# Output weights of a mixture of experts: split during the attention, loaded in split form by expert, with another order at the hand-over

## The chip, the cores and the metric

The kernel runs on one core of a Trainium2 chip. The metric is the device time of one execution in microseconds. A core has the engines TensorE (PE; its weight loads are PEld), VectorE (DVE), ScalarE (ACT), GpSimd (POOL) and SyncE (SP), each with a queue that it works through in order, and 16 DMA engines that the queues of SP and POOL feed.

## What is computed

A tower with one layer over 32 sequences of 128 tokens, 192 channels wide, in float32:

```
h = layernorm(emb + (graph @ emb) @ dense_w + dense_b) * gamma + beta
h = h + attention(layernorm(h))    # 12 heads of 64, a band of 65 keys, softmax with zeros outside
x2 = layernorm(h)
logits = x2 @ Wr                   # 8 experts
top 2 experts of each token, softmax over the two logits
h = h + sum over the 2 of weight * (gelu(x2 @ Wi[e].T + bi[e]) @ Wo[e].T + bo[e])   # 768 hidden
```

With these inputs the router sends nearly all tokens to two of the experts (31 and 32 tiles of 128 rows, 2 for a third one, worked out from the reference's inputs).

## The kernel before

**Precision.** The products of attention and experts are made from pairs: a weight w is kept as a high part (a copy rounded to float32r) and a low part (w minus the high part), which stand side by side. An output weight Wo[e] is 128x1152 raw and 128x2304 in this wide form.

**Attention** (`attention_part`). One loop over s = 0 to 29 (`LOOP`) pipelines the 32 elements, two to a pair. For element s, TensorE makes the scores in two halves, ScalarE copies them to `score`, SyncE writes them to DRAM (`write_scores`, L277: shear<-score) and reads the band back skewed (`read_band`, L286: prob<-shear); VectorE takes the maximum (L888), GpSimd subtracts it (L464), ScalarE makes the exponentials, VectorE normalises (L897 to L907), and TensorE turns the probabilities and weighs and projects the values (L1219, L1234, L1242). Then come the residual (L917), the second layernorm whose reciprocal deviation GpSimd makes (`rstd2_`, L474 and L476), `norm2`, the turned rows (`turn_x2`), and the router's logits (L1261, `take_logits`). Elements 30 and 31 are finished by an order written out by hand behind the loop.

**Routing.** Per batch of pairs (`BATCHES`), VectorE picks the two best experts (`choose`, its last step is_any at L966), TensorE ranks the tokens by expert (`rank`, L1270 and L1272), VectorE turns ranks into slot positions (`place`), and GpSimd writes (token, weight) into the table `slots` in DRAM by indirect DMAs, two for each element (`scatter`, L484). Batch 3 holds elements 22 to 25, batch 4 elements 26 to 29, batch 5 the last two. When all ranks are known, VectorE makes a plan of 20 dependent steps (L1116 to L1135): which expert owns which of 71 tiles, and at which row of `slots` a tile begins (`row_of`).

**Weights of the experts.** In the loop the input weights are loaded in 16 parts (`load_raw`), split (`high_raw` on ScalarE, `low_raw` on GpSimd, L469) and stored to DRAM in split form, `w_up` (`store_split`). The output weights are loaded raw, straight into the low halves of `w_out`, at the hand-over (`load_out`); ScalarE copies the high halves (`out_high`), VectorE subtracts (`out_low`, L1001 and L1610). `w_out` and `w_in_all` lie on memory of the attention, so these loads wait for its last users.

**Experts** (`expert_part`). SyncE waits for the plan and for the landing of all scatters (`fetched`), then reads each tile's rows of `slots` (`load_pair`, L1468) and loads the input weights of experts 1 to 7 in between (`load_up`). GpSimd gathers a tile's token rows (`gather`, L1510; six ahead of the adds) and adds finished rows into the output by an indirect DMA with accumulation (`add`, L1522). An add waits for the one two tiles before it, the first ones and those at a change of expert for the one just before. TensorE turns the rows (L1638, L1639), makes the hidden layer (L1653, 10 products), turns it (L1665, 6) and makes the output (L1676, 12), two tiles ahead with the rows.

## Time and profile before

| | us |
|---|---|
| median of 3 runs | 901.29 (899.75 to 901.68) |
| the profiled execution | 899.94 |
| its span | 897.9 |
| TensorE busy | 796.5 (89%) |
| VectorE, ScalarE, GpSimd busy | 561.3, 436.5, 479.6 |
| share of the chain that ended last: PE, DVE, DMA, POOL, issue | 68%, 11%, 7%, 6%, 6% |

The span runs from the first to the last instruction of the profiled execution; 2.04 us of its time lie outside. A chain of waits is followed back from the last instruction, at each step to what released it. A row of a timeline gives the start, the duration, the engine, line and operation, what it writes and reads with sizes, and in brackets how long the engine idled before it and what released it. A row of windows gives the busy time of PE, PEld, DVE, ACT and POOL in a stretch, then TensorE's granted clock (1.00 is 2.4 GHz), the busy share of the DMA engines and their GB/s.

### The profile page before, as it was taken

How to read it: one execution, taken by the hardware profiler on the slowest of the kernel's cores; microseconds unless marked ns; L12 is line 12 of the kernel's file. 1: busy time of each engine (PE TensorE's matmuls, PEld its weight loads, DVE VectorE, ACT ScalarE, POOL GpSimd, SP SyncE). 2: the span in 40 equal slices, each digit the busy share in tenths (PEclk: the TensorE clock that was granted, in tenths of full speed). 3: DMA queues.
4: the chain of work that ended last, by engine and by line, in shares of the span. 5: the costliest groups of instructions: out<-in, count | busy, mean ns of one | idle time of the engine just before them, and what ended most of it. 6: DMA issues, size and time to landing. Idle time of an engine off the chain costs nothing.

```text
span 897.9 us, 19640 instructions
## 1 busy us (share of the span) xinstructions
PE 796.5 (89%) x6264; PEld 737.0 (82%) x6264; DVE 561.3 (63%) x1435; ACT 436.5 (49%) x873; POOL 479.6 (53%) x466
## 2 busy tenths in 40 slices
PE   1387999999999999999999851699999999999995
...
GB/s 202 44 51 138 143 130 162 151 144 117 148 169 122 162 121 171 139 136 117 139 104 165 143 199 142 185 176 244 62 56 51 53 52 53 54 56 53 37 16 0
DMA packets 167097, 103.40 MB, mean 115 GB/s; under 512 B 76650, under 2 KB 154668, under 8 KB 167002
## 3 DMA queue, kind: packets, MB, share of 16 engines
...
q14 instruction: 39, 0.32, 0.2%
...
## 4 chain that ended last, share of the span: by engine, by line
PE 68%; DVE 11%; DMA 7%; POOL 6%; issue 6%; ACT 1%; SPq 1%; POOLq 0%; DVEq 0%; ACTq 0%
PE ps_h L1653 13%; PE ps_y L1676 13%; PE ps_r L1185 9%; PE ps_o L1242 5%; PE ps_hT L1665 5%; PE ps_r L1193 5%; PE ps_s L1209 4%; PE ps_o L1234 4%; PE ps_r L1219 3%; POOL slots L484 2%; DMA prob<-shear 2%; PE ps_m L1164 2%; PE ps_m L1156 2%; DMA w_dense<-in_dense_b 1%; DMA ffn_x<-x_rows,ffn_pair 1%
## 5 line engine op out<-in xcount | busy, mean ns | idle before, releaser
L1522 POOL DMA_INDIRECT out_rows<-ffn_yw,ffn_pair x71 | 112.0, 1578 | 117.3 <-DMA out_rows<-ffn_yw,ffn_pair 66.4
L1653 PE MATMUL ps_h<-w_in_all,ffn_xT 128*128 (+1 forms) x710 | 144.4, 349 | 0.5 <-issue 0.5
L1653 PEld LDWEIGHTS ps_h<-w_in_all,ffn_xT 128*128 128x128 f32 (+1 forms) x710 | 114.7, 191 | 17.9 <-issue 0.9
L1596 DVE TENSOR_TENSOR ffn_y_part<-ps_y,ffn_out_b 128x192 f32<-128x192 f32 x71 | 25.4, 357 | 132.1 <-PE ps_y L1676 132.1
L1560 ACT ACTIVATE ffn_hT_hi<-ps_hT 128x512 fp32r<-128x512 f32 (+1 forms) x142 | 61.9, 488 | 84.4 <-PE ps_hT L1665 84.4
L464 POOL TENSOR_TENSOR prob<-prob,band_max 128x780 f32<-128x780 f32 x32 | 48.9, 1530 | 91.3 <-DVE band_max L892 91.2
L1552 ACT ACTIVATE ffn_h<-ps_h 128x768 f32<-128x768 f32 x71 | 57.7, 812 | 80.3 <-PE ps_h L1653 79.1
L1676 PE MATMUL ps_y<-w_out,ffn_hT_hi 128*128 x426 | 93.0, 354 | 0.7 <-ACT ffn_hT_hi L1560 0.7
L1510 POOL DMA_INDIRECT ffn_x<-x_rows,ffn_pair x71 | 77.4, 1090 | 27.1 <-issue 20.7
L585 ACT ACTIVATE score<-ps_s 128x1024 f32<-128x1024 f32 x64 | 51.9, 812 | 81.1 <-PE ps_s L1209 81.1
L484 POOL DMA_INDIRECT slots<-entry,pos x64 | 65.7, 1027 | 18.6 <-issue 18.1
L1193 PE MATMUL ps_r<-w_v,xT 128*128 128x384 f32 (+1 forms) x320 | 73.9, 361 | 1.0 <-DVE probT L810 0.9
L1589 DVE TENSOR_TENSOR ffn_hT_lo<-ps_hT,ffn_hT_hi 128x512 fp32r<-128x512 f32 (+1 forms) x142 | 72.6, 553 | 3.2 <-ACT ffn_hT_hi L1560 1.1
L1185 PE MATMUL ps_r<-xT,w_q 128*128 128x256 f32 (+1 forms) x480 | 72.4, 299 | 2.0 <-DVE xT L871 2.0
L1676 PEld LDWEIGHTS ps_y<-w_out,ffn_hT_hi 128*128 128x128 f32 x426 | 72.1, 189 | 1.0 <-issue 0.9
L1242 PE MATMUL ps_o<-w_o,oT 128*128 128x192 f32 x384 | 69.1, 330 | 2.7 <-ACT oT L585 2.7
L1185 PE MATMUL ps_r<-xT,w_k 128*128 128x256 f32 (+1 forms) x480 | 68.6, 291 | 1.2 <-ACT v L585 1.2
L1219 PE MATMUL ps_r<-ident,prob 128*128 128x128 f32 x384 | 59.5, 282 | 9.6 <-DVE prob L907 6.4
L1185 PEld LDWEIGHTS ps_r<-xT,w_q 128*128 128x128 f32 (+1 forms) x480 | 63.3, 198 | 4.7 <-issue 4.7
L1242 PEld LDWEIGHTS ps_o<-w_o,oT 128*128 128x128 f32 x384 | 61.7, 190 | 3.3 <-ACT oT L585 3.3
L1185 PEld LDWEIGHTS ps_r<-xT,w_k 128*128 128x128 f32 (+1 forms) x480 | 62.3, 194 | 2.0 <-ACT v L585 1.5
L1676 PE MATMUL ps_y<-w_out,ffn_hT_lo 128*128 x426 | 60.2, 277 | 0.0
...
## 6 DMA issues: line engine op xcount, KB each, us to landing
...
```

The lines of the kernel that those rows point to most:

```text
L484: pool.indirect_dma_start(slots, bass.IndirectOffsetOnAxis(ap=pos[:, c, n:n + 1], axis=0), entry[:, c, n, :], None).then_inc(scattered, 16)
L1185: mm = pe.matmul(bank[:, h * 2 * S:(h + 1) * 2 * S], w_split[m][0:n, cw, c0:c0 + P], xT[p % 3][0:n, cx, :], start=i == 0, stop=i == len(TE ...
L1193: mm = pe.matmul(bank[:, 0:A // 2], xT[p % 3][0:k, cx, j * S:(j + 1) * S], w_v[0:k, cw, half * (A // 2):(half + 1) * (A // 2)], start=i == ...
L1219: mm = pe.transpose(bank[:, (h % 4) * S:(h % 4 + 1) * S], prob[:, t % 3, h], ident[:])
L1242: mm = pe.matmul(ps_attn, oT[:, c, :], w_o[:, c, :], start=c == 0, stop=c == AC - 1)
L1510: pool.indirect_dma_start(x[k][:], None, x2_rows, bass.IndirectOffsetOnAxis(ap=token(t), axis=0), bounds_check=T - 1, oob_is_err=False).th ...
L1522: pool.indirect_dma_start(out, bass.IndirectOffsetOnAxis(ap=token(t), axis=0), yw[t % 3][:], None, bounds_check=T - 1, oob_is_err=False, c ...
L1552: act.activation(h[t % 2][:], ps_h[t % 2][:, 0:F], ACT.Gelu).then_inc(gelu_done, 1)
L1560: act.activation(hT_hi[:, c0:c1, :], ps_hT[:, c0 * P:c1 * P].rearrange("p (c s) -> p c s", s=P), ACT.Copy).then_inc(hT_high, 1)
L1589: dve.tensor_tensor(hT_lo[:, c0:c1, :], ps_hT[:, c0 * P:c1 * P].rearrange("p (c s) -> p c s", s=P), hT_hi[:, c0:c1, :].bitcast(f32), ALU.s ...
L1653: mm = pe.matmul(ps_h[t % 2][:, c0:c1], xT[k][0:n, cx, :], w_in[0:n, bass.ds(e, 1), cw, c0:c1].rearrange("p o f -> p (o f)"), start=i == 0 ...
L1676: mm = pe.matmul(ps_y[:, 0:n], hT[:, c, :], w_out[:, bass.ds(e, 1), c, 0:n].rearrange("p o n -> p (o n)"), start=c == 0 and hT is hT_hi, s ...
```

## The change

The output weights take the way of the input weights. In iterations 0, 4, ... 28 of the loop one expert's raw output weights are loaded (`load_down`, behind the band's read); an iteration later ScalarE copies the high part (`high_down`), another one later GpSimd subtracts (`low_down`), and in the third both are stored to a new DRAM tensor `w_down` (`store_down`, behind the stores of the input weights), in rows of 192 floats. The last expert's subtraction and store stand behind the loop. `out_high` and `out_low` are gone. Experts 0 and 1 get their wide output weights (1152 KB each) and input weights at the hand-over; experts 2 to 7 get both in the expert stage, one expert at a time, behind the reads of 28 tiles' rows and then of 8 more each.

At the hand-over SyncE issues both last score writes and band reads ahead of the stores and of the last input weights; the split of these moves behind the exponentials of element 31 (ScalarE) and behind its subtraction (GpSimd). GpSimd scatters elements 22 to 25 ahead of the last reciprocal deviation (before: 22 to 24). On VectorE the placement of batch 3 is done in one go ahead of the residual of element 28, the logits of pair 13 are taken ahead of the maximum of element 30, and the placement of batch 4 goes ahead of the last residual; TensorE ranks batch 4 ahead of the last output product. The plan takes 16 steps: the running sum over the experts is one product with a triangular mask and one reduction, and the rows come after 12 steps, of which the mask is made ahead.

```diff
+OUT_AT = {4 * e: e for e in range(NE)}
-PLAN_OPS = 20
+ROW_OPS, PLAN_OPS = 12, 16
...
+            def load_down(e):
+                if e:
+                    sp.wait_ge(down_out, 32 * e)
+                sp.dma_start(down_raw[:], dram["wout"][e].rearrange("(c p) n -> p c n", p=P)).then_inc(down_in, 16)
+
+            def store_down(e):
+                sp.wait_ge(down_lo_done, e + 1)
+                sp.dma_start(w_down[e, :, :, 0:D], down_hi[:].bitcast(f32)).then_inc(down_out, 16)
+                sp.dma_start(w_down[e, :, :, D:2 * D], down_raw[:]).then_inc(down_out, 16)
+
             def load_out(e):
-                if e == 0:
-                    sp.wait_ge(band_in[(B - 1) % 3], 16 * ((B - 1) // 3 + 1))
-                    for j in range(6):
-                        product_done(sp, ("qk", NP - 1, j))
-                    sp.wait_ge(x_lo, 2 * NP)
-                    sp.wait_ge(kept, NP)
-                    sp.wait_ge(score_mm, 2 * B)
-                    for n in (B - 4, B - 3):
-                        for half in range(2):
-                            product_done(sp, ("v", n, half))
-                sp.dma_start(w_out[:, e, :, D:2 * D].bitcast(f32), dram["wout"][e].rearrange("(c p) n -> p c n", p=P)
-                             ).then_inc(out_raw[e], 16)
+                for j in range(6):
+                    product_done(sp, ("qk", NP - 1, j))
+                sp.wait_ge(x_lo, 2 * NP)
+                sp.wait_ge(kept, NP)
+                sp.wait_ge(down_out, 32 * (e + 1))
+                sp.dma_start(w_out[:, e].bitcast(f32), w_down[e]).then_inc(weights_in[e], 16)
...
+                    if s in OUT_AT:
+                        load_down(OUT_AT[s])
...
+                    if s - 3 in OUT_AT:
+                        store_down(OUT_AT[s - 3])
             write_scores(B - 2)
-            store_h2(NP - 3)
-            load_raw(RAW_AT[B - 2])
-            store_x2(NP - 3)
             write_scores(B - 1)
             read_band(B - 2)
             read_band(B - 1)
-            store_split(RAW_AT[B - 2])
+            store_h2(NP - 3)
+            store_x2(NP - 3)
+            load_raw(RAW_AT[B - 2])
+            store_down(NE - 1)
             load_out(0)
-            load_up(0)
             load_out(1)
             store_h2(NP - 2)
             store_x2(NP - 2)
-            load_out(2)
-            load_out(3)
+            store_split(RAW_AT[B - 2])
+            load_up(0)
+            load_up(1)
             store_h2(NP - 1)
             store_x2(NP - 1)
-            for e in range(4, NE):
-                load_out(e)
             for k in range(2):
                 sp.wait_ge(out_done[k], 16 * NP // 2)
                 sp.wait_ge(x2_out[k], 32 * NP // 2)
+            sp.wait_ge(down_out, 32 * NE)
...
+
+            def low_down(e):
+                pool.wait_ge(down_hi_done, e + 1)
+                pool.tensor_tensor(down_raw[:], down_raw[:], down_hi[:].bitcast(f32), ALU.subtract).then_inc(down_lo_done, 1)
...
+                    if s - 2 in OUT_AT:
+                        low_down(OUT_AT[s - 2])
...
             rstd2_(NP - 3)
             subtract_max(B - 3)
-            for n in range(20, 22):
+            low_down(NE - 1)
+            for n in range(20, 23):
                 scatter(n)
             subtract_max(B - 2)
-            low_raw(RAW_AT[B - 2])
+            scatter(23)
             rstd2_(NP - 2)
             subtract_max(B - 1)
-            for n in range(22, 25):
+            low_raw(RAW_AT[B - 2])
+            for n in range(24, 26):
                 scatter(n)
             rstd2_(NP - 1)
-            for n in range(25, B):
+            for n in range(26, B):
                 scatter(n)
             pool.wait_ge(scattered, 16 * 2 * B)
...
-            def out_high(e):
-                act.wait_ge(out_raw[e], 16)
-                copy(w_out[:, e, :, 0:D], w_out[:, e, :, D:2 * D].bitcast(f32)).then_inc(out_hi, 1)
+            def high_down(e):
+                act.wait_ge(down_in, 16 * (e + 1))
+                copy(down_hi[:], down_raw[:]).then_inc(down_hi_done, 1)
...
+                if s - 1 in OUT_AT:
+                    high_down(OUT_AT[s - 1])
...
             o_t(B - 4, 1)
-            high_raw(RAW_AT[B - 2])
...
             exps(B - 1)
+            high_raw(RAW_AT[B - 2])
             o_t(B - 2, 0)
             o_t(B - 2, 1)
             x2_t(NP - 2)
@@ -797,13 +821,8 @@
             o_t(B - 1, 0)
             o_t(B - 1, 1)
             exp_gap(IN_STEPS)
-            out_high(0)
             x2_t(NP - 1)
-            for e in range(1, 4):
-                out_high(e)
             exp_gap(IN_STEPS + 1)
-            for e in range(4, NE):
-                out_high(e)
...
-            def out_low(e):
-                dve.wait_ge(out_hi, e + 1)
-                dve.tensor_tensor(w_out[:, e, :, D:2 * D], w_out[:, e, :, D:2 * D].bitcast(f32),
-                                  w_out[:, e, :, 0:D].bitcast(f32), ALU.subtract).then_inc(out_split, 1)
...
+            planned = [0]
+
+            def step_of(ins):
...
+            step_of(dve.tensor_tensor(upper[:], expert_no[:].unsqueeze(2).broadcast_to([P, NE, NE]),
+                                      expert_no[:].unsqueeze(1).broadcast_to([P, NE, NE]), ALU.is_ge))
             maximum(B - 3)
             turned(B - 4, 1)
             norm2(NP - 3)
             normalise(B - 3)
             values(B - 2, 0)
-            place(IN_STEPS - 1, True, False)
+            place(IN_STEPS - 1, True, True)
             residual2(B - 4)
             values(B - 1, 0)
             turned(B - 3, 1)
+            take_logits(NP - 3)
             maximum(B - 2)
-            place(IN_STEPS - 1, False, True)
-            take_logits(NP - 3)
             residual2(B - 3)
             normalise(B - 2)
             maximum(B - 1)
@@ -1094,43 +1119,30 @@
             take_logits(NP - 2)
             turned(B - 1, 1)
             choose(IN_STEPS)
+            place(IN_STEPS, True, True)
             residual2(B - 1)
-            place(IN_STEPS, True, True)
             norm2(NP - 1)
-            out_low(0)
             take_logits(NP - 1)
             choose(IN_STEPS + 1)
             place(IN_STEPS + 1, True, True)
...
             step_of(dve.tensor_reduce(tiles[:], over[:], AX.X, ALU.add))
-            step_of(dve.tensor_copy(upto[0][:], tiles[:]))
-            for i in range(3):
-                d = 1 << i
-                step_of(dve.tensor_copy(upto[i + 1][:, 0:d], upto[i][:, 0:d]))
-                step_of(dve.tensor_tensor(upto[i + 1][:, d:NE], upto[i][:, d:NE], upto[i][:, 0:NE - d], ALU.add))
+            step_of(dve.tensor_tensor(spread[:], upper[:], tiles[:].unsqueeze(1).broadcast_to([P, NE, NE]), ALU.mult))
+            step_of(dve.tensor_reduce(upto[:], spread[:], AX.X, ALU.add))
             step_of(dve.tensor_scalar(jump[:], tiles[:], float(-P), float(REGION), ALU.mult, ALU.add))
             step_of(dve.tensor_tensor(passed[:], tile_no[:].unsqueeze(2).broadcast_to([P, TILES, NE]),
-                                      per_expert(upto[3]), ALU.is_ge))
-            step_of(dve.tensor_reduce(owner[:], passed[:], AX.X, ALU.add))
-            step_of(dve.tensor_scalar(expert_of[:], owner[:], float(NE - 1), None, ALU.min))
+                                      per_expert(upto), ALU.is_ge))
...
             step_of(dve.tensor_scalar(row_of[:], row_f[:], float(NOWHERE), None, ALU.min))
+            assert planned[0] == ROW_OPS, planned[0]
+            step_of(dve.tensor_reduce(owner[:], passed[:], AX.X, ALU.add))
+            step_of(dve.tensor_scalar(expert_of[:], owner[:], float(NE - 1), None, ALU.min))
             step_of(dve.tensor_tensor(changed[:], owner[:, 1:TILES], owner[:, 0:TILES - 1], ALU.is_gt))
...
+            rank(IN_STEPS, NP - 2)
             output(B - 1)
-            rank(IN_STEPS, NP - 2)
...
-                sp.wait_ge(weights_in[e], 32)
-                sp.wait_ge(out_split, e + 1)
+                sp.wait_ge(weights_in[e], 48)
                 sp.sem_inc(w_ready, 1)
...
-            def load_up(e):
+            def load_weights(e):
                 sp.dma_start(w_in[:, e, 0:3].bitcast(f32), w_up[e, 0:3].rearrange("c p f -> p c f")
                              ).then_inc(weights_in[e], 16)
                 sp.dma_start(w_in[0:66, e, 3].bitcast(f32), w_up[e, 3, 0:66]).then_inc(weights_in[e], 16)
-
-            sp.wait_ge(planned, PLAN_OPS)
+                sp.dma_start(w_out[:, e].bitcast(f32), dram["w_down"][e]).then_inc(weights_in[e], 16)
+
+            ready(0)
+            sp.wait_ge(planned, ROW_OPS)
             sp.wait_ge(fetched, 16 * 2 * B)
-            ready(0)
             for t in range(4):
                 load_pair(t)
             sp.dma_start(out_b[:], bass.AP(dram["bo"].tensor, 0, [[0, P], [D, NE], [1, D]])).then_inc(b_ready, 16)
             for t in range(4, 12):
                 load_pair(t)
-            load_up(1)
-            load_up(2)
-            for t in range(12, 20):
+            ready(1)
+            for t in range(12, 28):
                 load_pair(t)
-            ready(1)
-            load_up(3)
-            load_up(4)
-            for t in range(20, 36):
+            load_weights(2)
+            for e in range(3, NE):
+                for t in range(8 * e + 4, 8 * e + 12):
+                    load_pair(t)
+                load_weights(e)
+                ready(e - 1)
+            for t in range(68, TILES):
                 load_pair(t)
-            ready(2)
-            for e in range(5, NE):
-                load_up(e)
-            for t in range(36, TILES):
-                load_pair(t)
-            for e in range(3, NE):
-                ready(e)
+            ready(NE - 1)
 
...
-            for e in range(1, 5):
-                out_low(e)
             for t in range(AHEAD):
                 low(t)
-            for e in range(5, NE):
-                out_low(e)
```

## Rows read from the trace of the kernel before

**Rows 1.** Windows: busy time, PEclk, DMA share, GB/s; loop's end with hand-over, expert stage

```profile
500.00:560.00 60.00, 30.32 (x254) 26.69 (x252) 37.13 (x119) 25.75 (x42) 31.44 (x31) 0.77 0.79 173
...
700.00:800.00 100.00, 100.00 (x685) 94.55 (x684) 56.64 (x161) 47.62 (x113) 60.47 (x46) 1.00 0.32 53
```

**Rows 2.** Windows of 2 us, stores of iterations 27 and 23; chain, score write 28

```profile
463.00:465.00 2.00, 2.00 (x16) 2.00 (x15) 0.30 (x1) 1.68 (x4) 0.00 (x0) 1.00 1.10 244
467.00:469.00 2.00, 2.00 (x24) 1.88 (x22) 1.83 (x7) 1.33 (x3) 0.71 (x1) 1.00 0.37 115
...
408.00:410.00 2.00, 2.00 (x18) 1.85 (x17) 1.85 (x3) 1.43 (x3) 1.82 (x2) 1.00 0.00 0
...
470.74 5.12 DMA shear<-score
```

**Rows 3.** Waits (total, times, longest): DVE 90 to 470, PE 400 to 470; DVE timeline

```profile
DVE band_max L888 <- DMA prob<-shear: 8.5, 5, 4.4
...
PE ps_r L1219 <- DVE qk_odd L810: 2.2, 1, 2.2
...
483.58 0.97 DVE L888 TENSOR_REDUCE band_max<-prob 128x12 f32<-128x780 f32 x1 [3.27 <-DMA prob<-shear]
```

**Rows 4.** Timeline of ScalarE: a copy of output weights, the exponentials of element 30

```profile
535.11 1.15 ACT L585 ACTIVATE w_out<-w_out 128x1152 fp32r<-128x1152 f32 x1
...
517.94 0.19 ACT L635 ACTIVATE e_zero<-band_max 128x12 f32<-128x12 f32 x1
```

**Rows 5.** Timeline of GpSimd in the loop: a subtraction, the wait in an even iteration

```profile
327.83 0.22 POOL L457 TENSOR_SCALAR ve<-mv 128x2 f32<-128x2 f32 x1 [4.49 <-DVE mv L855]
...
333.55 1.83 POOL L469 TENSOR_TENSOR up_raw<-up_raw,up_hi 65x768 fp32r<-65x768 f32 x1
```

**Rows 6.** Timelines of TensorE and VectorE at the hand-over

```profile
513.04 1.06 PE L1261 MATMUL ps_m<-w_router,x2T 96*128 96x8 f32 x8
...
534.03 2.22 PE L1242 MATMUL ps_o<-w_o,oT 128*128 128x192 f32 x12 [0.53 <-ACT oT L585]
536.08 0.18 PE L1270 MATMUL ps_m<-is_any,before 128*128 128x40 bf16 x1
...
514.38 0.96 DVE L888 TENSOR_REDUCE band_max<-prob 128x12 f32<-128x780 f32 x1 [3.84 <-DMA prob<-shear]
...
519.95 0.93 DVE L897 TENSOR_REDUCE band_sum<-prob 128x12 f32<-128x780 f32 x1
...
534.70 0.19 DVE L966 TENSOR_TENSOR is_any<-is 128x32 bf16<-128x32 f32 x1
```

**Rows 7.** GpSimd's last scatters (timeline), the plan's last step, the chain at its end

```profile
538.62 1.06 POOL L484 DMA_INDIRECT slots<-entry,pos  x1 [0.19 <-DVE entry L995]
539.98 1.54 POOL L484 DMA_INDIRECT slots<-entry,pos  x1 [0.30 <-issue]
...
554.68 0.23 DVE L1135 SCALAR_TENSOR_TENSOR add_after<-changed,adds_no 128x70 int32<-128x70 f32 x1
...
556.78 2.80 DMA slots<-entry,pos
```

**Rows 8.** Timelines of VectorE and GpSimd: subtractions of output weights, gathers

```profile
562.23 5.20 DVE L1610 TENSOR_TENSOR w_out<-w_out 128x1152 fp32r<-128x1152 f32 x4
...
564.87 2.17 POOL L1510 DMA_INDIRECT ffn_x<-x_rows,ffn_pair  x1 [0.31 <-issue]
...
640.10 1.06 POOL L1510 DMA_INDIRECT ffn_x<-x_rows,ffn_pair  x1 [0.30 <-issue]
```

**Rows 9.** Waits of TensorE 580 to 640; adds (timeline); a gather in the chain

```profile
PE ps_xT L1638 <- DMA ffn_x<-x_rows,ffn_pair: 1.0, 2, 0.8
...
589.23 1.59 POOL L1522 DMA_INDIRECT out_rows<-ffn_yw,ffn_pair  x1 [2.27 <-DMA out_rows<-ffn_yw,ffn_pair]
...
599.39 1.59 POOL L1522 DMA_INDIRECT out_rows<-ffn_yw,ffn_pair  x1 [7.21 <-DMA ffn_pair<-slots]
...
620.07 7.87 DMA ffn_x<-x_rows,ffn_pair
```

44 lines of the change are left out of this document (22 added, 22 removed).

## The prediction

> **What bounds the kernel now.** I read the busy time by stretch first. From 700 to 800 us TensorE has no idle time: 685 matmuls, 30 a tile, so 22.8 tiles and 4.38 us for each. From 500 to 560 us it is busy for 30.3 of 60 us [rows 1]. So there are three places in which a change of order can count: the attention loop, where TensorE stalls only if something comes late; the hand-over; and the expert stage, if its transfers come late. The waits give the loop's stalls, the timelines of the single engines the hand-over, the chain of waits its end.
>
> **Part 1, output weights split inside the loop.** Eight loads (576 KB) move from the hand-over into the loop, eight stores of 1152 KB are added, and the loads of the wide form move into the expert stage.
>
> *Transfers in the loop.* Each new store follows the stores of the input weights in an odd iteration and runs before the score write of iteration 4, 8, ... 28. While such stores run, the DMA engines move 244 GB/s, so 1152 KB (1.18 MB) takes 4.8 us. Ahead of iteration 28's score write (470.74) the old stores are done about 467.8 (the 2 us from 467 are 0.37 busy) [rows 2]; the gap is 2.9 us, and the write, and the band read behind it, come 1.9 us late. What lateness costs: in iteration 28 VectorE waits 3.27 us for the band. In the loop it waits five times, 8.5 us in all and 4.4 us at the longest, and TensorE loses 2.2 us behind that one [rows 3]; so 2.2 us are hidden, the rest goes through. Iterations 28 and 24 (the 4.4) have used up this cover; the others have some 2 us left and hide 1.9. Iteration 28 pays 1.9. Iteration 24 pays 0 to 1.9; the DMA engines are idle already at 408 us, before its write [rows 2], so I take 0.1. Together **+2.0**, with 0 (all hidden) and 3.8 as its ends.
>
> *Engines in the loop.* ScalarE's copy of 128x1152 takes 1.15 us [rows 4]. Eight leave the hand-over, where they stand in idle time, so nothing is won; eight go to the ends of odd iterations, where other products of TensorE follow and cover them. The last stands directly ahead of the scores of element 30 and delays them by 0 to 1.15 us; I take 0.5, and count it in part 2. GpSimd's subtraction of 128x768 takes 1.83 us, so 128x1152 takes 2.74 (estimate); it stands at the end of an even iteration, where GpSimd idles 4.49 us before its next operation [rows 5]. Cost nothing; without that cover 2.7 us each. SyncE's new wait ahead of a load, for the store before it, comes an iteration after that store and behind the band's read; what stands behind it is the next iteration's score write, and the wait is over long before.
>
> **Part 2, the order of the hand-over.** Before: score write 31 and band read 30 wait on SyncE behind three other transfers; after, they go first and band 30 lands earlier. But VectorE now takes the logits of pair 13 ahead of the maximum of band 30, and the product that makes them ends at 513.04+1.06=514.10, with the 0.5 above 514.6. The maximum began at 514.38 [rows 6], so the earlier band is worth nothing. From there to the end of the exponentials it took 517.94+0.19-514.38=3.75 us [rows 4, 6]; after, 514.6+3.75=518.4. Before, the placement lay between and the normalisation began at 519.95 [rows 6]: 1.55 us won. The copy of the last input weights (768 of 1152 columns, so 0.8 us) now stands on ScalarE ahead of the next turned outputs, which leaves 0.7. Then the ranking of batch 4 goes ahead of the last output product. Its input is_any ends at 534.70+0.19=534.89, 0.7 earlier 534.2; the rank has two such groups of 0.18 us, so with hand-overs 0.4, and the product starts at 534.6 instead of 534.03 [rows 6]: 0.55 *later*. Everything behind that product is late by as much: the residual, and the reciprocal deviation on GpSimd.
>
> Behind that deviation stand GpSimd's last scatters, which the chain of waits runs through. Before: 14, the first at 538.62, the last at 556.78, 13 steps in 18.16 us; one was blocked for 0.5 (1.54 against 1.06) by VectorE's subtraction of the output weights; without it 1.36 a step. Two are moved ahead, into time in which GpSimd waits. After: 538.62+0.55=539.17, + 11 x 1.36 = 554.1, and 2.80 us to land [rows 7] gives 556.9 against 559.58: **-2.7**. Ends: -4.1 if the 0.55 is not lost and the 0.7 stays, -1.0 if ranking and copy come another microsecond late and the cadence stays 1.40.
>
> *SyncE at the hand-over.* The moved store of the last input weights waits for GpSimd's subtraction behind element 31's; behind it on SyncE stand the input weights of experts 0 and 1 and the last rows of x2. They are needed from 560 us on, and the subtraction can run from about 528 us; I cost it at nothing, and some 20 us of room would have to go before it counts.
>
> *The plan.* Its last step ended at 554.91 [rows 7], 4.7 us before the scatters had landed; shorter or not, it is not waited for. Worth nothing while the scatters land last; without that cover the four steps less would be worth about 1 us.
>
> *First gathers.* The second gather took 2.17 us while VectorE ran four subtractions of output weights (562.23 to 567.43, 1.30 each, so the third began at 564.83, just ahead of it); a gather elsewhere takes 1.06 [rows 8]. The subtractions are gone and the second tile's rows, for which TensorE waits before its first product, come 1.1 us earlier, with 0 and 1.2 as ends: **-1.1**. The Trainium skill (SBUF — State Buffer, Who interferes with whom) holds that such a subtraction takes only the shared read interface and infers that descriptor generation needs the write one, so it would not be in the way; by that the term would be 0 and the sum 1.1 higher. The rows speak against it, and I go by them.
>
> **Part 3, expert stage.** Before, TensorE waits 1.0 us in all for gathered rows from 580 to 640, where seven input weights are loaded [rows 9]. After, 28 tiles' rows are read first, then 6 x 2.5 MB follow, each behind eight tiles' rows. Adds into the output have two in flight: while the loads run, one issued at 589.23 held its successor until 599.39 [rows 9], 10.2 us, more than two tiles (8.8). The first loads now start after the first three adds, which wait for each other singly, so I take 0.4 us of waiting in all: **-0.6**, ends -1.0 and +8.8.
>
> **Sum.** +2.0 -2.7 -1.1 -0.6 = -2.4 us. The profiled execution is 899.94 us (span 897.9 and 2.04 around it), so 897.5; the median of the runs is 901.29, 1.35 above it, and there it makes **898.9**.
>
> **Rivals.**
> *Nothing to be seen.* Iteration 24 pays its 1.9 and the ranking takes another 0.5 of the hand-over, 2.3 in all: 901.2. For it: each gained step has another wait right behind it, as the 0.55 shows. Against: two scatters less are simply two steps of 1.36. Chance 0.22.
> *Slower: the adds fall behind.* The loads of 15 MB at some 250 GB/s last 60 us, 14 tiles. If each add lands 10.2 us after its issue, two in flight give 5.1 us a tile against 4.38, so lateness grows by 0.7 a tile to 10 us, and gathers stand behind adds on GpSimd. One add was 7.2 us late and TensorE lost only 1.0 [rows 9], so 3 to 10 us come through; with 6 instead of 0.4 the time is 898.9+5.6=904.5. It decides from 8.8 us of landing. For it: the loads are sustained here; against: a gather in the last burst landed in 7.9 [rows 9], and the adds start this stretch on time. Chance 0.14. The Trainium skill (DMA: Bandwidth & Descriptors, Queues, rings and completion order) says that each DMA engine takes turns between queues by whole packets; if the wide weights' rows of 9216 bytes, against 3072 now, make longer packets, the adds would wait longer, on this rival's side. No run here shows that.
> *Slower: the new stores are slow.* Their rows are 768 bytes. At half the rate (122 GB/s, 9.7 us) score writes come 6.8 us late; five iterations pay 4.6 and two 6.8, 36.6 in all, 34.6 more than the sum has: 933.5. It decides from 5 us of store. Against it: the stores measured at 244 GB/s share the engines with other small rows. Chance 0.06.
> *More gained.* The stores are hidden wholly (-2.0) and the 0.8 of the moved copy lies in idle time: 896.1. Chance 0.10.
>
> **How the numbers follow.** Forecast 0.48, rivals as given. What a measurement of this kernel can tell from no change is about 0.2%, 1.8 us, so below 899.5 counts as faster and above 903.1 as slower. Faster: 0.46 of the forecast and 0.10, 0.56; same: 0.22 and 0.02, 0.24; slower: 0.20. The range goes from 895 (the last rival with half a microsecond each from the scatters' and the gathers' ends) to 904.5 (adds behind); of the rest, the slow stores and the worst of the adds are left out. Forecast alone: 896.5 to 900.5.
>
> **What would show it.** Right: the last 12 scatters follow a reciprocal deviation that ends about 0.5 us after the old place plus the loop's shift; they land about 2.7 us earlier by that measure; the second gather takes about 1.1 us; VectorE's wait for band 28 is near 5 us. Wrong: waits for bands in every fourth iteration (stores slow); waits of TensorE for gathered rows from 590 to 650 us (adds behind); normalisation of band 30 that starts before 517 us, which would mean that the logits were not what held it.

## The result, and the profile after

The changed kernel takes 909.24 us (median of 7 runs, 905.12 to 910.81) where the kernel before takes 901.68 beside it (7 runs, 899.75 to 903.61): a ratio of **1.0081** (95% interval 1.0056 to 1.0107). It is slower by 0.8%. The forecast was 898.9 with a range up to 904.5.

The profiled execution spans 907.0 us, 9.1 more than the 897.9 of the kernel before. Two profiles were taken of each kernel; the second pair (`y1_changed_again`, `y2_before_again`) comes from a comparison in which the kernel before takes 907.6 us, so times are compared inside a pair and runs by their ratio to the kernel before beside them. Moments in us:

| moment | before | changed | later by | second pair |
|---|---|---|---|---|
| VectorE begins the maximum of element 30 | 514.38 | 517.36 | +2.98 | +3.13 |
| GpSimd begins the last scatter | 556.78 | 556.22 | -0.56 | -1.17 |
| it has landed | 559.58 | 560.93 | +1.35 | +1.03 |
| first product of the first expert tile | 570.48 | 572.18 | +1.70 | +1.27 |
| end of the span | 897.9 | 907.0 | +9.1 | +8.0 |

So in these profiles the loop lost about 3 us, the hand-over won 3.5 to 4.3 and gave about 2 of it back at the landing, and the expert stage lost 7.4 (334.8 against 327.4 from its first product to the end; 6.7 in the second pair). The stage is the result; of the rest 1.7 us is left (1.3 in the second pair).

*Shares.* The chain of the changed kernel, by engine (SPq is SyncE's queue, 1% of the chain before), and its windows, as [rows 1]:

```profile
PE 60%; DVE 12%; SPq 8%; issue 7%; POOL 6%; DMA 5%; ACT 2%; ACTq 0%; POOLq 0%; DVEq 0%
```

```profile
500.00:560.00 60.00, 34.03 (x284) 30.00 (x281) 39.52 (x116) 18.70 (x36) 35.59 (x33) 0.79 0.72 182
700.00:800.00 100.00, 100.00 (x686) 94.55 (x685) 56.32 (x161) 47.40 (x114) 60.70 (x46) 1.00 0.33 53
```

From 700 us on the two kernels are the same: 686 matmuls here, 685 there.

*The loop.* VectorE's timeline of the changed kernel, the maxima of elements 16, 20 and 28, and the logits of pair 13 ahead of element 30 (as [rows 3, 6]):

```profile
304.09 0.97 DVE L907 TENSOR_REDUCE band_max<-prob 128x12 f32<-128x780 f32 x1 [1.85 <-DMA prob<-shear]
363.49 0.97 DVE L907 TENSOR_REDUCE band_max<-prob 128x12 f32<-128x780 f32 x1 [1.48 <-DMA prob<-shear]
486.42 0.97 DVE L907 TENSOR_REDUCE band_max<-prob 128x12 f32<-128x780 f32 x1 [4.49 <-DMA prob<-shear]
517.27 0.17 DVE L829 COPY logits<-ps_m 128x16 f32<-128x16 f32 x1 [3.60 <-PE ps_m L1273]
517.36 0.95 DVE L907 TENSOR_REDUCE band_max<-prob 128x12 f32<-128x780 f32 x1
```

The kernel before has these maxima at 302.14 (after a wait of 0.34), 360.25 (no wait) and 483.58 (3.27). Lateness is 0.45 us up to element 15, 1.95 at 16, 3.24 at 20, falls to 1.64 at 24 and is 2.84 at 28. So it does not come at one place. Why at 16: the windows from 284 to 300 us, in which the store of the fourth expert precedes the score write of element 16. First the changed kernel, then the kernel before (the last two numbers are DMA share and GB/s):

```profile
284.00:292.00 8.00, 8.00 (x69) 7.35 (x68) 5.42 (x10) 4.87 (x10) 6.14 (x8) 1.00 1.10 223
292.00:300.00 8.00, 8.00 (x76) 7.58 (x75) 6.99 (x21) 4.57 (x11) 2.49 (x5) 1.00 1.02 216
```

```profile
284.00:292.00 8.00, 8.00 (x70) 7.35 (x69) 5.57 (x11) 4.56 (x8) 6.15 (x8) 1.00 0.40 101
292.00:300.00 8.00, 8.00 (x76) 7.58 (x75) 6.74 (x21) 5.18 (x10) 2.29 (x5) 1.00 0.85 190
```

Up to about iteration 24 a load of the graph and one of raw input weights stand between the odd iteration's stores and the band's read. With the new store these no longer fit: the DMA engines are full for the whole stretch.

Single places are uncertain, since the loop differs between executions of one kernel. Six profiles have the stores at these places (the two of the changed kernel, `x1_no_idle_experts`, `x2_short_rows`, `x3_three_adds`, `w3_rows_4608`): VectorE waits 1.7 to 5.3 us for band 16, 1.4 to 2.5 for band 20 and 3.9 to 5.4 for band 28. In the two of the kernel before it waits 0.3 and 0.9, none and 1.1, 3.3 and 4.5; in `y4_three_experts`, which stores nothing behind iteration 11, 0.9, 1.6 and 3.0. So the wait at 16 goes with the stores. At 28 the ranges overlap, and at 20 a kernel without the stores waits as long, so there they are not shown to be the cause.

*Start of the experts.* GpSimd's first two gathers and the second tile's turn on TensorE, as [rows 8], and the last scatter's landing from the chain, as [rows 7]:

```profile
564.63 1.06 POOL L1518 DMA_INDIRECT ffn_x<-x_rows,ffn_pair  x1 [7.43 <-DMA ffn_pair<-slots]
565.99 1.01 POOL L1518 DMA_INDIRECT ffn_x<-x_rows,ffn_pair  x1 [0.31 <-issue]
570.98 0.48 PE L1637 MATMUL ps_xT<-ident,ffn_x 128*128 128x128 f32 x1 [2.68 <-DMA ffn_x<-x_rows,ffn_pair]
```

```profile
556.22 4.71 DMA slots<-entry,pos
```

The second gather is short now (1.01 against 2.17), but its rows come no earlier: the tile is turned 6.35 us after the first gather's start, 5.78 before. And the last scatter takes 4.71 us to land, where 2.80 was assumed.

*The expert stage.* Windows of the changed kernel, its adds on GpSimd, TensorE's waits for gathered rows from 578 to 680 us (as [rows 9], where 580 to 640 held all of it), and the time from issue to landing of the adds and then of the gathers that were issued from 600 to 660 us:

```profile
600.00:620.00 20.00, 18.61 (x125) 17.33 (x124) 10.65 (x32) 9.09 (x22) 8.98 (x8) 1.00 0.97 278
620.00:640.00 20.00, 17.11 (x108) 15.96 (x108) 8.73 (x24) 7.78 (x18) 10.12 (x8) 0.94 0.94 261
640.00:660.00 20.00, 17.79 (x117) 16.47 (x117) 10.28 (x28) 8.66 (x20) 8.77 (x8) 0.98 0.96 285
```

```profile
604.40 1.58 POOL L1530 DMA_INDIRECT out_rows<-ffn_yw,ffn_pair  x1 [3.02 <-DMA out_rows<-ffn_yw,ffn_pair]
...
616.78 1.58 POOL L1530 DMA_INDIRECT out_rows<-ffn_yw,ffn_pair  x1 [6.14 <-DVE ffn_yw L1614]
...
626.23 1.58 POOL L1530 DMA_INDIRECT out_rows<-ffn_yw,ffn_pair  x1 [3.26 <-PE ps_xT L1638]
...
637.48 1.58 POOL L1530 DMA_INDIRECT out_rows<-ffn_yw,ffn_pair  x1 [5.06 <-DMA ffn_pair<-slots]
```

```profile
PE ps_xT L1637 <- DMA ffn_x<-x_rows,ffn_pair: 6.5, 5, 2.4
```

```profile
DMA to landing us min/median/max: 3.5/9.8/11.5
```

```profile
DMA to landing us min/median/max: 6.0/7.5/9.9
```

The four adds are every second one: 12.4, 9.4 and 11.2 us lie between them, where two tiles take 8.8. An add waits for the one two tiles before it, so its landing sets the pace. (The releasers in brackets are whatever came last by the profile; VectorE's rows and the pairs had long been there.) A gather stands behind each add, six tiles ahead, and from 614 us on TensorE waits for its rows. It idles 1.39, 2.89 and 2.21 us in the three windows. Around a wait of 2.35 us that ends at 637 its granted clock falls too (0.94 in the middle window).

### The profile page after: what moved, and what is told of

It is laid out like the page before. It is cut to its first block, busy times and chain, and to the rows that moved or that the text cites. A ratio compares the mean times of both kernels' runs of the same rounds, so it can differ in the third digit from the quotient of the medians.

```text
span 907.0 us, 19662 instructions
## 1 busy us (share of the span) xinstructions
PE 797.9 (88%) x6264; PEld 737.9 (81%) x6264; DVE 568.1 (63%) x1423; ACT 435.1 (48%) x873; POOL 497.8 (55%) x474
## 4 chain that ended last, share of the span: by engine, by line
PE 60%; DVE 12%; SPq 8%; issue 7%; POOL 6%; DMA 5%; ACT 2%; ACTq 0%; POOLq 0%; DVEq 0%
PE ps_y L1675 11%; PE ps_h L1652 10%; PE ps_r L1197 8%; PE ps_o L1254 6%; PE ps_r L1205 4%; PE ps_s L1221 4%; PE ps_hT L1664 4%; SPq L1478 3%; PE ps_r L1231 3%; SPq L1479 3%; PE ps_o L1246 3%; PE ps_m L1176 2%; POOL slots L502 2%; PE ps_m L1168 2%; DMA w_dense<-in_dense_b 1%
## 5 line engine op out<-in xcount | busy, mean ns | idle before, releaser
L1518 POOL DMA_INDIRECT ffn_x<-x_rows,ffn_pair x71 | 74.9, 1055 | 30.7 <-issue 20.7
```

Of the source, the lines that this page charges most:

```text
L1518: pool.indirect_dma_start(x[k][:], None, x2_rows, bass.IndirectOffsetOnAxis(ap=token(t), axis=0), bounds_check=T - 1, oob_is_err=False).th ...
```

## The experiments

Ratio to the kernel before beside it, and the time from the first expert product to the end of the profiled execution (327.4 and 327.6 in the kernel before):

| kernel | ratio (95% interval) | stage, us |
|---|---|---|
| changed | 1.0081 (1.0056 to 1.0107) | 334.8 |
| `y1_changed_again` | 1.0073 (1.0046 to 1.0100) | 334.3 |
| `x1_no_idle_experts` | 0.9993 (0.9968 to 1.0018) | 326.2 |
| `x2_short_rows` | 0.9975 (0.9954 to 0.9996) | 325.4 |
| `w3_rows_4608` | 0.9976 (0.9947 to 1.0005) | 327.5 |
| `x3_three_adds` | 1.0067 (1.0033 to 1.0101) | 340.1 |
| `x4_stores_halved` | 1.0022 (0.9994 to 1.0049) | 334.3 |
| `y3_stores_even` | 1.0011 (0.9991 to 1.0031) | 325.4 |
| `y4_three_experts` | 0.9920 (0.9895 to 0.9945) | 325.6 |
| `z1_early` | 0.9928 (0.9901 to 0.9954) | 325.5 |
| `z2_early_bias` | 0.9934 (0.9910 to 0.9959) | 326.9 |
| `z3_early_bias_rank` | 0.9926 (0.9900 to 0.9951) | 326.7 |
| `z4_bias_handover` | 0.9923 (0.9900 to 0.9947) | 325.6 |
| `w1_bias_early` | 0.9942 (0.9918 to 0.9966) | 325.4 |
| `w2_small_reads` | 0.9933 (0.9904 to 0.9963) | 327.1 |

### What makes the adds late

**`x1_no_idle_experts`.**

```diff
-            load_weights(2)
             for e in range(3, NE):
...
-                load_weights(e)
-                ready(e - 1)
+                if e > 5:
+                    load_weights(e)
+                if e - 1 > 5:
+                    ready(e - 1)
+                else:
+                    sp.sem_inc(w_ready, 1)
```

> The changed kernel without the expert-stage loads of experts 2 to 5 (10 of 15 MB). With these inputs they own no tile, so the output stays complete; only experts 6 and 7 are loaded in the stage. Theory A: the 15 MB stream is what costs 7.4 us between the first expert product and the end (334.8 us against 327.4 in the kernel before), because adds land later than two tiles (8.8 us) after their issue. Then TensorE's waits for gathered rows after the first tiles fall from some 7 us to 2 at most, adds land within 8.8 us but for two or three beside the two loads that are left, and the time falls from 909.2 by 5 to 7, to about 903. Rival L: the loss lies in the attention loop and the hand-over; then the time stays within 2 us of 909.2.

The stage takes 326.2 us, 8.6 less than in the changed kernel, and the ratio falls by 0.0080 to 0.0088, 7 to 8 us. The adds that were issued from 600 to 660 us land so:

```profile
DMA to landing us min/median/max: 3.5/4.0/10.0
```

Until 639 us, while no weights are loaded, no recorded add needs more than 4.2 us; beside the loads of the two experts that are left they need 6.5 to 10.0. So the loss does come from the loads, and from the stage. It doesn't tell whether from their bytes or their form.

**`x2_short_rows`.** The same bytes, in rows of 1536 and not 9216 bytes:

```diff
-                sp.dma_start(w_out[:, e].bitcast(f32), dram["w_down"][e]).then_inc(weights_in[e], 16)
+                sp.dma_start(w_out[:, e].bitcast(f32), dram["w_down"][e].rearrange("c p n -> p c n")).then_inc(weights_in[e], 16)
...
-    dram["w_down"] = nc.dram_tensor("w_down", (NE, P, FC, 2 * D), f32, kind="Internal").ap()
+    dram["w_down"] = nc.dram_tensor("w_down", (NE, FC, P, 2 * D), f32, kind="Internal").ap()
```

> The changed kernel with the wide output weights kept in DRAM chunk by chunk, so that a load takes rows of 1536 bytes and not of 9216; the same bytes, loads and stores. Theory B: adds wait behind long rows (packets of 9216 bytes); then adds land within 8.8 us while the weights are loaded, TensorE's waits for gathered rows fall from some 7 us to 2, and the time falls by 4 to 6. Theory A (the volume of the stream makes an add land after 9 to 12 us, whatever its rows): the time stays within 1.5 us of 909.2 and adds still land after 9 to 12 us. A third way: shorter rows move fewer bytes in a second, the stream becomes longer, and the time rises by 1 to 3.

Its windows, and three adds in a row:

```profile
600.00:620.00 20.00, 20.00 (x139) 18.91 (x139) 10.85 (x32) 9.67 (x25) 12.14 (x9) 1.00 0.99 277
620.00:640.00 20.00, 20.00 (x137) 18.95 (x136) 11.25 (x32) 9.74 (x24) 11.67 (x10) 1.00 1.02 282
640.00:660.00 20.00, 20.00 (x139) 18.82 (x138) 11.27 (x33) 9.33 (x23) 12.31 (x10) 1.00 1.02 261
```

```profile
626.77 1.58 POOL L1530 DMA_INDIRECT out_rows<-ffn_yw,ffn_pair  x1 [1.30 <-DVE ffn_yw L1614]
...
631.30 1.57 POOL L1530 DMA_INDIRECT out_rows<-ffn_yw,ffn_pair  x1 [1.58 <-DMA out_rows<-ffn_yw,ffn_pair]
...
635.56 1.58 POOL L1530 DMA_INDIRECT out_rows<-ffn_yw,ffn_pair  x1 [1.32 <-DMA ffn_pair<-slots]
```

The DMA engines are as full as in the changed kernel (0.99 to 1.02, 261 to 282 GB/s); yet TensorE has no idle time at all, and adds follow each other by a tile. So the bytes alone are not it. The counts of DMA packets from 600 to 660 us, changed kernel and then this one, show the difference:

```profile
DMA packets 11696, 16.48 MB, mean 275 GB/s; under 512 B 6806, under 2 KB 8329, under 8 KB 10963
```

```profile
DMA packets 15003, 16.39 MB, mean 273 GB/s; under 512 B 6679, under 2 KB 12183, under 8 KB 14993
```

Of the changed kernel's packets 733 have 8 KB or more, of this one's 10. The result fits theory B; theory A falls. The ratio falls by about 0.010, some 9 us, more than the expected 4 to 6.

Two things limit this. The trace has no landing of an add here: their spacing shows only that they land within some 8.8 us, which is all that is needed. And the gathers gain next to nothing (7.5 in the changed kernel):

```profile
DMA to landing us min/median/max: 6.6/7.3/7.9
```

Short rows alone are also no guarantee. The kernel before held an add for 10.2 us from 589 to 599 us [rows 9], beside two loads of input weights that SyncE had issued one right behind the other. Their rows have 3072 bytes, and the packets of that stretch have all but two under 8 KB:

```profile
DMA packets 2230, 2.80 MB, mean 254 GB/s; under 512 B 1254, under 2 KB 1382, under 8 KB 2228
```

**`w3_rows_4608`.** The second point on the row size:

```diff
-    dram["w_down"] = nc.dram_tensor("w_down", (NE, P, FC, 2 * D), f32, kind="Internal").ap()
+    dram["w_down"] = nc.dram_tensor("w_down", (NE, 2, P, FC // 2, 2 * D), f32, kind="Internal").ap()
```

> The changed kernel with the wide output weights loaded in rows of 4608 bytes, half of 9216; the stores are issued in two halves each, with the same bytes and row size. It is the second point on the row size: with 9216 bytes adds land up to 11.5 us after their issue and TensorE waits some 7 us for gathered rows from 600 to 660 us, with 1536 bytes it waits less than 1. Theory B (adds wait behind long packets): adds issued beside the loads hold their second successor for 8.8 to 11 us, and TensorE waits 1 to 4 us, between the two; the ratio is 1.000 to 1.004. Rival: 1536 bytes helped by something else than the length of the packet (the place of the rows in DRAM); then 4608 bytes stand like 9216, with 6 us and more of waiting and a ratio of 1.006 or above.

```profile
PE ps_xT L1639 <- DMA ffn_x<-x_rows,ffn_pair: 0.8, 2, 0.6
```

In much of this stretch an add is 9.0 to 10.4 us behind the one two tiles before it, between the other two kernels, and the six tiles of gathers ahead absorb most of that: 0.8 us of waiting, a stage of 327.5 us. The waiting and the ratio are below the expected 1 to 4 us and 1.000 to 1.004. The order of the three row sizes is as expected, which speaks against the rival (the place in DRAM), though each layout has another place as well; the ratio (0.9976) can't be told from that of 1536 bytes.

**`x3_three_adds`.**

```diff
-        added = [sem(f"added{k}") for k in range(2)]
+        added = [sem(f"added{k}") for k in range(3)]
...
-                if t > 2:
+                if t > 4:
...
+                    pool.wait_ge(added[t % 3], 16 * (t // 3))
+                    pool.wait_ge(added[(t - 2) % 3], one_more)
+                    pool.wait_ge(added[(t - 1) % 3], last)
```

> The changed kernel with three adds in flight and not two (a third semaphore, a fourth buffer of finished rows, one more step at the end of the plan). Theory A: an add that lands 9 to 12 us after its issue then is no longer late, since three tiles are 13.2 us; TensorE's waits for gathered rows between 600 and 660 us fall from some 7 us to 1, and the time falls by 5 to 7, to about 903. Theory C: the gathers themselves are late because the DMA engines are full; then the waits fall to no less than 4 us and the time falls by 2 at most.

The stage takes 340.1 us, 5 more than in the changed kernel. The adds show why:

```profile
592.72 1.59 POOL L1534 DMA_INDIRECT out_rows<-ffn_yw,ffn_pair  x1 [1.45 <-DMA ffn_pair<-slots]
603.54 1.57 POOL L1534 DMA_INDIRECT out_rows<-ffn_yw,ffn_pair  x1 [7.87 <-DMA ffn_pair<-slots]
615.22 1.58 POOL L1534 DMA_INDIRECT out_rows<-ffn_yw,ffn_pair  x1 [8.75 <-DMA ffn_pair<-slots]
618.48 1.57 POOL L1534 DMA_INDIRECT out_rows<-ffn_yw,ffn_pair  x1 [0.31 <-issue]
...
636.82 1.57 POOL L1534 DMA_INDIRECT out_rows<-ffn_yw,ffn_pair  x1 [1.79 <-DMA ffn_pair<-slots]
```

My edit made the first five adds wait for each other singly (three before), and two of these waits fell into the loads: 10.8 and 11.7 us each, in which one add lands. From 636.82 on, 4.4 us lie between adds while the loads run on to 660 us. But the landings that the trace has there are 4.5 us (the add at 645.64) and 3.5 (658.89), so that three in flight would carry a landing of 11 us is not shown, and the experiment has no verdict in time.

### What the loop pays

**`y1_changed_again`, `y2_before_again`.** No edit.

> The changed kernel once more, without an edit, beside the other three on one chip: the reference for them, and a second execution to read. Theory A and B alike: from the first expert product to the end it takes 333 to 336 us, and adds issued between 600 and 660 us hold their second successor for 9 to 12.5 us. The attention loop may end several us later or earlier than in the first profile, since the copies of it that were run with an edit behind the loop came to the last maxima 2.6 to 9.6 us later than to the first ones.

> The kernel before once more, without an edit, for a second profile of its attention loop. If the lateness of the loop varies from execution to execution only with the new stores, its maxima follow the first profile within 1 us all through; if the loop varies by itself, the waits for bands at elements 14, 16, 24 and 28 differ from the first profile by 2 us and more.

The stage repeats (334.3, 327.6). The maxima of element 28, changed and then before:

```profile
492.58 0.96 DVE L907 TENSOR_REDUCE band_max<-prob 128x12 f32<-128x780 f32 x1 [4.85 <-DMA prob<-shear]
```

```profile
488.26 0.97 DVE L888 TENSOR_REDUCE band_max<-prob 128x12 f32<-128x780 f32 x1 [4.48 <-DMA prob<-shear]
```

The kernel before alone came 4.7 us later here than in its first profile, with no edit. Counted from element 2, the changed loop is later by 2.4 us at element 30 in both pairs; 0.6 more was lost ahead of it in the first pair, 0.7 in the second. That both pairs agree is partly luck: `x1_no_idle_experts` and `x3_three_adds` have the changed kernel's loop and ran on one chip, and counted from element 2 they come to element 30 at +9.4 and +2.5 us against the first profile of before; at element 2 itself they are 2.0 us apart. So this loop varies by several us between executions, in the kernel before too, and a profile or a pair of them doesn't give the price of a transfer in it; ratios over many runs do.

**`x4_stores_halved`.**

```diff
+                    if s - 2 in OUT_AT:
+                        store_down_high(OUT_AT[s - 2])
...
-                        store_down(OUT_AT[s - 3])
+                        store_down_low(OUT_AT[s - 3])
```

> The changed kernel with the store of each split output weight in two: the high half goes an iteration earlier, in an even iteration behind the band's read, the low half stays in the odd one. Theory: the attention loop is 3.1 us late at the logits of pair 13 because 1152 KB run ahead of a score write (1.5 us lost at element 16, 1.35 at 20, 1.2 at 28); with 576 KB the score write and band read come 2.4 us earlier and VectorE's cover takes the rest, so that the maximum of element 28 starts no more than 1 us after the old place (2.84 now) and the time falls by 2 to 3. Rival: the DMA engines' total in two iterations is what counts and the stores only move the lateness to the odd elements; then the maxima of elements 16 to 29 stay 1.5 to 3 us late and the time stays within 1 us of 909.2.

Counted from element 2, the maximum of element 28 is 5.2 us late against the first profile of before, so the bound of 1 us is missed; against the second profile (4.3 late itself) it is 0.9. The ratio is 0.0051 below `y1_changed_again`, some 4.6 us, from another comparison. The stage is as long (334.3), so that gain would lie in the loop, but no profile shows it there.

**`y3_stores_even`.** Short rows, and the stores behind the bands' reads of even iterations:

```diff
+                    if s - 2 in OUT_AT:
+                        store_down_high(OUT_AT[s - 2])
+                    if s - 4 in OUT_AT:
+                        store_down_low(OUT_AT[s - 4])
                     if s in OUT_AT:
                         load_down(OUT_AT[s])
```

> The changed kernel with rows of 1536 bytes for the wide output weights, and with both stores of an expert moved out of the odd iterations: the high half behind the band's read two iterations after the load, the low half behind the band's read four iterations after it. Theory of the loop: what costs there is not the store alone but the store in the same stretch as the load of the graph, of the raw input weights and the store of x2, which all stand between a score write and its band's read (1.06 mean DMA share from 284 to 300 us against 0.62 before); behind the read there is idle time (0.4 mean from 298 to 306 us). Then the maxima of elements 16, 20 and 28 come within 1 us of the same place relative to element 14 as in the kernel before, and the time is 2 to 4 us below the kernel with the short rows alone, which stood at 0.9975 of the kernel before: about 0.994. Rival: the loop's transfers fill the DMA engines whatever their order; then it stays within 0.002 of 0.9975.

A miss: 1.0011, no better than the short rows alone. In these single profiles its lateness up to element 28 (2.5 us) is below that of `x2_short_rows` (6.3), but element 29 waits 5.06 us for its band. The load of the next raw output weights now waits on SyncE for the store just ahead of it, is issued at 488.27 and runs ahead of the score write of 488.74, whose landing then takes 8.2 us (its band's read is issued at 496.97).

**`y4_three_experts`.**

```diff
-OUT_AT = {4 * e: e for e in range(NE)}
+OUT_AT = {0: 0, 4: 6, 8: 7}
```

> The changed kernel with rows of 1536 bytes, in which the output weights of experts 0, 6 and 7 alone are split and stored, in iterations 0 to 11 of the loop, and those of experts 1 to 5, which own no tile with these inputs, are left out everywhere, as are the stage's loads of experts 2 to 5; the output stays complete. It gives the price of the five later stores in the loop against the kernel with short rows alone (0.9975 of the kernel before). Theory: the loop pays about 3 us for them, all from element 16 on, so the ratio falls to about 0.994, and the maxima of elements 16 to 29 stand where those of the kernel before stand, within 1 us, counted from element 14. Rival (the loop hides the stores, as the first 15 elements do): the ratio stays within 0.002 of 0.9975.

0.9920, against 0.9975 with short rows alone: 5 us for the five later stores (2 to 8 by the two intervals, an estimate), more than the expected 3. What else is left out, the hand-over's load of expert 1 and the stage's of experts 2 to 5, saves nothing in the stage (325.6 and 325.4). The maximum of element 28 is 1.4 us late counted from element 2, that of `y2_before_again` 4.3. The maxima are not within 1 us of the first profile of before as expected: element 20 is 4.2 us late counted from 14, with no store of output weights behind iteration 11.

**`z1_early`.** Short rows, and all eight experts in iterations 0 to 17, where there is room:

```diff
-OUT_AT = {4 * e: e for e in range(NE)}
+OUT_AT = {2 * e: e for e in range(NE)}
...
-        down_raw = sb("down_raw", [P, FC, D])
+        down_raw = [sb(f"down_raw{k}", [P, FC, D]) for k in range(2)]
...
+                    if s - 2 in OUT_AT:
+                        store_high(OUT_AT[s - 2])
...
-                        store_down(OUT_AT[s - 3])
+                        store_low(OUT_AT[s - 3])
```

> The changed kernel with rows of 1536 bytes for the wide output weights and one expert every two iterations of the loop (0 to 14), with a second raw buffer; the high half is stored in an even iteration behind the band's read, the low half in the odd one after, and nothing of this is left from element 18 on. Theory: up to element 15 the loop has room for the stores (no maximum later than 0.5 us there in any run so far), from element 16 on it has none; so the price of the later stores goes (0.9975 to 0.992 of the kernel before when five of eight were left out), and the ratio is 0.991 to 0.994, with maxima 16 to 29 within 1.5 us of the kernel before on the same kind of chip, counted from element 14. Rival: double the transfers overrun the first 16 elements as well; then maxima 2 to 16 fall behind by 2 us and more, and the ratio is 0.9975 or above.

**0.9928**: it beats both kernels. Up to element 14 no maximum is more than 0.3 us later than in the first profile of before, counted from element 2, so the early iterations hold twice the stores. From 16 on they are up to 3.8 us late counted from element 14 (element 20), not within 1.5 as expected; the time comes out as expected all the same. With the packets mended and the stores in the right iterations, the change is worth 6.5 us.

### What the hand-over pays

**`z2_early_bias`.** As `z1_early`, and:

```diff
-            sp.dma_start(out_b[:], bass.AP(dram["bo"].tensor, 0, [[0, P], [D, NE], [1, D]])).then_inc(b_ready, 16)
             for t in range(4, 12):
                 load_pair(t)
+            sp.dma_start(out_b[:], bass.AP(dram["bo"].tensor, 0, [[0, P], [D, NE], [1, D]])).then_inc(b_ready, 16)
...
-            dve.wait_ge(b_ready, 16)
             for t in range(TILES):
+                if t == 1:
+                    dve.wait_ge(b_ready, 16)
```

> As the run before in this call, and the load of the output bias for all experts (128 rows of 6144 bytes) stands behind the rows of the first twelve tiles, not of the first four; VectorE waits for it ahead of the first sum with the bias. Theory: in the changed kernel the second gather is no longer slow (1.01 us against 2.17), but its rows land 4 us later because the bias is being loaded at 358 GB/s at that moment, so what the missing subtractions won is lost again; then the second tile's rows come 1.5 to 2.7 us earlier relative to the first gather and the time falls by as much, a ratio 0.002 to 0.003 lower. Rival: something else lands the rows (a gather needs 4 us there anyway); the ratio stays within 0.001.

```profile
561.77 1.07 POOL L1528 DMA_INDIRECT ffn_x<-x_rows,ffn_pair  x1 [8.50 <-DMA ffn_pair<-slots]
```

```profile
566.87 0.44 PE L1648 MATMUL ps_xT<-ident,ffn_x 128*128 128x128 f32 x1 [1.37 <-DVE ffn_xT L1601]
568.07 3.56 PE L1663 MATMUL ps_h<-w_in_all,ffn_xT 128*128 x10 [0.54 <-issue]
```

The second tile is turned 5.10 us after the first gather and no longer waits for its rows; the first product comes after 6.30 us (7.24 in `z1_early`, 7.55 in the changed kernel). That is 0.9 to 1.3 us, less than the expected 1.5 to 2.7, and the time doesn't show it. In this profile it is lost again: TensorE works at the lower clock until 576 us (0.50 granted from 574 to 576, 0.92 from 576 to 578), as in `z1_early`, where it began 4.6 us later, and the first output sum is 10.97 us after the first product, 9.60 in `z1_early`.

**`z3_early_bias_rank`.** As `z2_early_bias`, with the old order of these two:

```diff
-            rank(IN_STEPS, NP - 2)
             output(B - 1)
+            rank(IN_STEPS, NP - 2)
...
-            place(IN_STEPS, True, True)
             residual2(B - 1)
+            place(IN_STEPS, True, True)
```

> As the run before in this call, with the ranking and placing of batch 4 behind the last output product and the last residual again, as in the kernel before. My step said that the ranking ahead of that product costs 0.55 us on the way to the last scatters. If so, the last reciprocal deviation ends 0.4 to 0.8 us earlier counted from the maximum of element 31, and the time falls by 0 to 0.7 us. Rival: the placing of batch 4 is then late for the last scatters (two of the twelve belong to it and eight to element 26 to 29), and they start later, not earlier; the time rises by 0.5 to 1.5 us.

From the maximum of element 31 (519.84 and 522.02) to the last residual it takes 14.70 us and not 15.80, to the first of the last scatters 17.37 and not 18.07, to the last of them 31.55 and not 32.45. So the ranking ahead does cost 0.7 to 0.9 us there; in the time (0.9926 and 0.9934) it can't be told.

**`z4_bias_handover`, `w1_bias_early`, `w2_small_reads`.** Three tries at the landing of the last scatter. The first is `z3_early_bias_rank` with 14 scatters at the end again, as below. The second is `z1_early` with the bias load issued while the last scatters run, the third `z2_early_bias` with eight small loads issued there, whose landing SyncE also awaits:

```diff
-            for n in range(20, 23):
+            for n in range(20, 22):
                 scatter(n)
             subtract_max(B - 2)
-            scatter(23)
...
-            for n in range(24, 26):
+            for n in range(22, 25):
                 scatter(n)
             rstd2_(NP - 1)
-            for n in range(26, B):
+            for n in range(25, B):
```

> As the run before in this call, with GpSimd's scatters also in the old order (14 and not 12 behind the last reciprocal deviation). In all profiles of the changed order the last scatter lands 4.7 to 5.8 us after its start, in the two of the old kernel 2.8 and 3.3, which the prediction did not see coming. If the order of the scatters makes this, the landing falls back to 2.8 to 3.3 and the time rises by 0.3 to 1 us only (two scatters more, 2.7 us, less 2.3). If it is made by something else, the landing stays at 4.7 to 5.8 and the time rises by 2 to 3 us.

> The changed kernel with rows of 1536 bytes and one expert every two iterations (the ratio of that is 0.9928 of the kernel before), and the load of the output bias issued while SyncE waits for the last scatter, right behind its wait for the plan, and not between the rows of the first tiles. Open is why the last scatter lands 4.7 to 6.4 us after its start in the changed kernel and 2.8 and 3.3 before, though its packets are done 2 us after the start in both. Theory I: DMA engines with nothing else to move report late (in the kernel before, raw output weights are loaded until 554 us, in the changed one nothing from 552 us on); then the load, running from about 555 to 558 us, brings the landing to 3 to 4 us and with the bias out of the gathers' way the time falls by 2 to 3 us, a ratio of 0.990. Theory II: the landing is late whatever else moves; then it stays at 5 us and more, the first gathers' rows still come 1 us earlier, and the ratio stays at 0.992 to 0.994. Theory III: the scatter queues behind the load; then it lands 6 to 8 us after its start.

> The changed kernel with rows of 1536 bytes, one expert every two iterations and the bias behind the rows of the first twelve tiles (0.9934 of the kernel before); in addition SyncE issues eight small loads (16 rows of 768 bytes each) behind its wait for the plan, while the last scatters run. Theory I (idle DMA engines report late): the last scatter lands 3 to 4 us after its start, not 5.8. Theory II (late whatever else moves): it lands 5 us and more after its start. The time shows 2 us less in the first case, nothing in the second.

The landing in the chains of `y2_before_again`, `y1_changed_again`, `z4_bias_handover` and `w1_bias_early`:

```profile
564.73 3.32 DMA slots<-entry,pos
```

```profile
563.56 5.52 DMA slots<-entry,pos
```

```profile
555.13 5.10 DMA slots<-entry,pos
```

```profile
559.02 6.30 DMA slots<-entry,pos
```

In `w2_small_reads` VectorE, which waits for it, starts at 564.14, 7.3 us after the last scatter's 556.84. So neither the order of the scatters nor that of the ranking makes the landing late (`z4_bias_handover` has both old orders), and loads at that moment bring it later and not earlier, which speaks against idle DMA engines as the cause. `z4_bias_handover` doesn't take the 2 to 3 us more that were expected (0.9923 against 0.9926); 1.2 us of them come back in its first output sum, 9.6 us after the first product and not 10.8 as in `z3_early_bias_rank`. In both kernels all packets of the last scatter are done 2 us after its start. Why its completion is seen 2 us later in the changed kernel **stays open**.

## Why the prediction was wrong, point by point

**The step that failed: "the first loads now start after the first three adds, which wait for each other singly, so I take 0.4 us of waiting in all" (-0.6).** The stage lost 7.4 us where 0.6 was to be won, near the +8.8 end that I had put on it. The mechanism was described as a rival: adds that land later than 8.8 us, two in flight. Here each add that was held came 9.3 to 12.4 us after the one two tiles before it, beginning with the one issued at 594 us, and TensorE waited 6.5 us where I had 0.4. I gave it 0.14, for two reasons that did not hold. "A gather in the last burst landed in 7.9": in the changed kernel gathers still land in 7.5 us (median, 600 to 660 us) while adds land in 9.8, so a gather says nothing about an add. And "the adds start this stretch on time" is true (4.4 us steps up to 598) but buys only the six tiles of gathers ahead. The 10.2 us of [rows 9] was the row to size it by, and it gives 10.2/2 = 5.1 us a tile.

The form of the loads decided it, not their 15 MB alone: with 1536-byte rows the same bytes at the same rate cost nothing, and the stage takes 325.4 us, 2.0 below the kernel before (the forecast's gain of 0.6 was there to be had). TensorE waits 6.5, 0.8 and 0 us for 9216, 4608 and 1536 bytes. The Trainium skill (DMA: Bandwidth & Descriptors, Queues, rings and completion order) says that a DMA engine takes turns between queues by whole packets. These waits agree with that; the gathers' landing, 7.5, 7.7 and 7.3 us in the median, doesn't show it, and why the adds alone gain stays open. The prediction had the row size in one conditional sentence and gave it no price of its own.

**Loop transfers, +2.0: +2.4 in both pairs of profiles counted from element 2 (+3.0 and +3.1 with what was lost before it), about 5 by the ratios of `x2_short_rows` and `y4_three_experts`.** The mechanism, stores ahead of a score write, fits the windows and the waits at 16. What I mis-sized is that iteration 28 pays 1.9, iteration 24 pays 0.1 and the others hide theirs. In the first pair element 28 lost 1.2 us, and elements 16 and 20 lost 1.5 and 1.3, which I had at 0 (1.6 came back from 21 to 24); how much of this the stores made at 20 and 28 isn't shown. I sized the free time at iteration 28, where no graph is loaded any more; in the iterations up to about 24 it is. VectorE's wait for band 28 is 4.49 us, near the 5 that was named.

**Loop engines, 0.** No wait of TensorE for them in the trace; the 0.6 to 0.7 us by element 2 were not foreseen, but lie within what two executions of this loop differ by there (97.64 and 99.65 in `x3_three_adds` and `x1_no_idle_experts`).

**Hand-over, -2.7: -3.5 and -4.3 up to the last scatter's start, about -1.6 and -2.1 with its landing.** The logits did hold the maximum of element 30 (517.27 and 517.36). The ranking does cost 0.7 to 0.9 us (0.55 foreseen). Twelve scatters at 1.33 us a step are as foreseen (1.36). The normalisation of element 30 begins at 521.13, 1.8 us earlier by that measure (1.55 foreseen), and the last reciprocal deviation ends at 541.38, 2.96 after the old place: the loop's shift without the extra 0.5. What failed is the 2.80 us of landing, taken over from one row: 4.71.

**Second gather, -1.1: +0.2 to +0.4 from the last scatter's landing to the first product.** The slow gather was read rightly: without the subtractions it takes 1.01 us. That is against the inference that I weighed from the Trainium skill (SBUF — State Buffer, Who interferes with whom). But the tile's rows came 0.57 us *later* after the first gather. The bias load is in the DMA engines at that moment (358 GB/s from 568 to 570 us), and with it moved (`z2_early_bias`) the tile is turned 1.25 us earlier. I had not asked what was next in line behind that stall.

**Plan and SyncE, 0 and 0.** As foreseen: the plan ends at 556.62, 4.3 us ahead of the landing.
